# Linear attention with random features: one loop per 128-token tile, and the same work as a feature pass and an unrolled tile pass

## The diff under test

The block is written anew. What it does now:

- The norm is no block of its own: its instructions stand at the head of the same block's queues (`n_.vector`, `n_.tensor`, `n_.scales`, `copy_turned`), and the buffers are set to zero on POOL meanwhile.
- **A feature pass** over all tokens comes first, in groups of 512 tokens: `project` (one product of 512 columns for q or k), `square` on DVE, `map_features` (eight products with 32 rows each, part j of the partitions into PSUM bank 4 + j, `lin` with `start`, `sq` on top), `exponentiate` (two Exp of 128x1024). Queries and keys of all tokens stay in `fv_feats`; there is no expanded `fv_qx`. The values go to `fv_values`, and POOL spreads them over a ring of three slots (`spread_values`).
- **A tile pass**, unrolled, all of sequence 0 and then all of sequence 1. `score` has 16 products for a tile, each with the 32 rows of one head and 128 columns, head h into bank 4 + h. `mask` is two instructions of 128x1024. `add_past` is 4 products of 128x128 with a state in which `own` (a 0/1 mask of each head's 32 partitions) has put zeros. The running state is summed in PSUM bank 0: `sum_state` has 16 products of 128*32 with 32 columns that add to it, and `renew_state` copies it out. No `sum_state` and no `turn_keys` for the last tile of a sequence, no `add_past` for the first.
- **The final norm** goes by parts that end at tiles 4, 8, 12, 14 and 16 (`ENDS`). Statistics, root and reciprocal of the first four parts stand between the tiles (`spread_of`, `take_root`, `invert`), their arithmetic is on POOL (`finish`, four TENSOR_TENSOR of up to 128x512), and DVE then measures x for the next block (`measure_final`). Only the last two tiles are left for DVE after the loop. `k.measured = True` makes the next block leave out its own measuring.

Of the long diff the core:

```diff
...
-        norm(k, load=load)
...
+        map_ps, proj_ps, v_bank = bank[4:8], bank[0:2], bank[2]
+        state_bank, sum_ps, tok_ps, key_ps = bank[0:4]
+        score_ps = bank[4:8]
+        tokens = lambda n: slice(n * P, (n + 1) * P)
+        group = lambda g: slice(g * 512, (g + 1) * 512)
+        part = lambda h: slice(h * M, (h + 1) * M)
+        LAST = CT - 1
+        turned = lambda n: n - n // CT
+        ENDS = (4, 8, 12, 14, 16)
+        BEGINS = (0,) + ENDS[:-1]
+        POOLED = len(ENDS) - 1
...
+            def spread_values(n):
+                pool.wait_ge(v_out.sem, v_out.at(n // GT + 1))
+                if n >= SLOTS:
+                    pool.wait_ge(sums.sem, sums.at(n - SLOTS + 2))
+                nc.gpsimd.tensor_copy(val[:, n % SLOTS, :, 0:D],
+                                      values[:, n, :].rearrange("p (h d) -> p h d", h=H)).then_inc(val_set.sem, 1)
+            def finish(i):
+                tiles = slice(BEGINS[i], ENDS[i])
+                shape = [P, ENDS[i] - BEGINS[i], P]
+                xs = k.xn[:, tiles, :]
+                pool.wait_ge(rstd_ready.sem, rstd_ready.at(i + 1))
+                nc.gpsimd.tensor_tensor(xs, xs, mv[:, tiles, 0:1].to_broadcast(shape), ALU.subtract)
+                nc.gpsimd.drain()
+                nc.gpsimd.tensor_tensor(xs, xs, gamma[:].unsqueeze(1).to_broadcast(shape), ALU.mult)
+                nc.gpsimd.drain()
+                nc.gpsimd.tensor_tensor(xs, xs, rstd[:, tiles].unsqueeze(2).to_broadcast(shape), ALU.mult)
+                nc.gpsimd.drain()
+                nc.gpsimd.tensor_tensor(k.x[:, tiles, :], k.x[:, tiles, :], xs, ALU.add).then_inc(final.sem, 1)
...
+            pool.wait_ge(n_.transposed.sem, n_.transposed.at(NG))
...
+            def map_features(i, g):
+                n = 2 * g + i
                 pe.wait_ge(squared.sem, squared.at(n + 1))
-                for i in range(2):
-                    pe.wait_ge(features.sem, features.at(2 * n))
-                    for j in range(2):
-                        ins = nc.tensor.matmul(map_ps[i][:, j * 2 * P:(j + 1) * 2 * P], projw[:, 2 * i + j, :],
-                                               qk[b][:, i, :, :].rearrange("p a n -> p (a n)"), start=True, stop=True)
-                    ins.then_inc(maps.sem, 1)
+                if n >= 1:
+                    pe.wait_ge(features.sem, features.at(n))
+                for w, of in enumerate((lin, sq)):
+                    for j in range(NGR):
+                        ins = nc.tensor.matmul(map_ps[j][:], projw[part(j), w, :], of[part(j), i, :], start=(w == 0),
+                                               stop=(w == 1), skip_group_check=True)
+                ins.then_inc(maps.sem, 1)
...
+            def score(n):
+                if n >= 1:
+                    pe.wait_ge(masked.sem, masked.at(n))
+                else:
+                    pe.wait_ge(features.sem, features.at(2 * NG))
                 for g in range(NGR):
                     for h in range(G):
+                        ins = nc.tensor.matmul(score_ps[h][:, tokens(g)], feats[part(h), 1, g, tokens(n)],
+                                               feats[part(h), 0, g, tokens(n)], start=True, stop=True)
+                ins.then_inc(scores.sem, 1)
...
+            def add_past(n):
+                pe.wait_ge(state_new.sem, state_new.at(turned(n)))
+                pe.wait_ge(sums_out.sem, sums_out.at(n))
+                for g in range(NGR):
+                    nc.tensor.matmul(sum_ps[:, tokens(g)], state[:, g, :, :].rearrange("p h v -> p (h v)"),
+                                     feats[:, 0, g, tokens(n)], start=(g == 0), stop=False, skip_group_check=True)
...
+            def sum_state(n):
+                m = turned(n)
+                pe.wait_ge(k_tok_out.sem, k_tok_out.at(m + 1))
+                if m:
+                    pe.wait_ge(state_new.sem, state_new.at(m))
                 for g in range(NGR):
+                    for h in range(G):
+                        ins = nc.tensor.matmul(state_bank[part(h), g * V:(g + 1) * V],
+                                               ktok[:, n % 2, g * P + h * M:g * P + (h + 1) * M],
+                                               val[:, n % SLOTS, g * G + h, :], start=(n % CT == 0 and g == 0), stop=True,
+                                               skip_group_check=True)
                 ins.then_inc(state_ps.sem, 1)
...
+            turn_keys(0)
+            score(0)
+            for n in range(NT):
+                if n + 1 < NT:
+                    score(n + 1)
+                if n >= 1:
+                    turn_attention(n - 1)
+                if n % CT:
+                    add_past(n)
+                add_tile(n)
+                if n >= 1:
+                    project_out(n - 1)
+                if n + 1 < NT and (n + 1) % CT != LAST:
+                    turn_keys(n + 1)
+                if n % CT != LAST:
+                    sum_state(n)
+                turn_sums(n)
+            turn_attention(NT - 1)
+            project_out(NT - 1)
...
+            def exponentiate(i, g):
+                act.wait_ge(maps.sem, maps.at(2 * g + i + 1))
+                for j in range(0, NGR, 2):
+                    ins = nc.scalar.activation(feats[:, i, j:j + 2, group(g)], k.banks[:, 4 + j:6 + j, :], ACT.Exp,
+                                               bias=log_scale[:, 0:1], scale=float(D) ** -0.5)
+                ins.then_inc(features.sem, 1)
...
+            def mask(n):
+                dve.wait_ge(scores.sem, scores.at(n + 1))
+                if n >= 2:
+                    dve.wait_ge(sums.sem, sums.at(n - 1))
+                for h in range(0, G, 2):
+                    ins = nc.vector.tensor_tensor(prod[:, n % 2, h:h + 2, :, :].rearrange("p h g n -> p (h g) n"),
+                                                  k.banks[:, 4 + h:6 + h, :].rearrange("p h (g n) -> p (h g) n", n=P),
+                                                  k.causal[:].unsqueeze(1).to_broadcast([P, 2 * NGR, P]), ALU.mult)
...
+            mask(0)
+            for n in range(NT):
+                if n + 1 < NT:
+                    mask(n + 1)
+                if n >= 1:
+                    read_output(n - 1)
+                for i in range(POOLED):
+                    if n == ENDS[i] + 1:
+                        invert(i)
+                if n % CT != LAST:
+                    renew_state(n)
+                if n >= 1:
+                    measure_output(n - 1)
+                for i in range(POOLED):
+                    if n == ENDS[i]:
+                        spread_of(i)
+                    if n == ENDS[i] + 3:
+                        measure_final(i)
+                divide(n)
+            measure_final(POOLED - 1)
+            read_output(NT - 1)
+            measure_output(NT - 1)
+            spread_of(POOLED)
+            invert(POOLED)
```

461 lines of the change are left out of this document (200 added, 261 removed).

## The program it belongs to

```
def softmax_kernel(x, proj):
    x = x * (1.0 / sqrt(x.shape[-1]))
    mapping = einsum('bhsd,md->bhsm', x, proj)
    correction = sum(x * x, axis=-1, keepdims=True) * 0.5
    return 1.0 / sqrt(proj.shape[0]) * exp(mapping - correction)

Q, K, V = split(x @ q_w + q_b), split(x @ k_w + k_b), split(x @ v_w + v_b)
qp, kp = softmax_kernel(Q, proj), softmax_kernel(K, proj)
# over the tokens of a sequence, in order:
ksum = ksum + k;  kv = kv + k[..., :, None] * v[..., None, :]
num = einsum('bhmd,bhm->bhd', kv, q);  den = einsum('bhm,bhm->bh', q, ksum)
attn = num / den
res = attn @ out_w + out_b + x
return gamma * (res - mu) * rsqrt(var + LN_EPS) + beta      # mu, var over the last axis
```

## Where the time went without the edit

| | us |
|---|---|
| median of 3 runs | 2425.98 |
| lowest and highest run | 2425.5, 2430.64 |
| the profiled execution, its own time | 2426.93 |
| its span in the trace | 2425.2 |
| PE busy, share of the span | 81% |
| DVE, ACT, POOL busy | 69%, 51%, 44% |

### Its profile

How to read it: one execution, slowest core, us unless ns; L and a number is a source line. 1 busy time by engine, 2 the same in 40 slices (tenths; PEclk the granted TensorE clock), 3 DMA queues, 4 the chain that set the end, 5 groups by cost and what they waited for, 6 DMA issues and landing times. The chain is left out here.

```text
span 2425.2 us, 37601 instructions
## 1 busy us (share of the span) xinstructions
PE 1963.6 (81%) x11855; PEld 1539.4 (63%) x11855; DVE 1666.0 (69%) x4439; ACT 1232.3 (51%) x2326; POOL 1062.6 (44%) x935
## 2 busy tenths in 40 slices
PE   4777759994777769986998998987993679998845
PEld 3666646663666658854887786666883457776634
DVE  4888844447888867657766865766666656766575
ACT  3676746654767645543555554334552245665321
POOL 3999960003999946530554654001551321111013
PEclk9999979996999969986998999998996879999877
DMA  3000000000000000001000000000000000000000
GB/s 114 1 0 0 0 16 1 0 0 1 0 0 0 0 1 1 1 5 56 1 1 1 1 1 28 1 0 9 1 1 0 0 27 1 2 2 16 5 0 18
DMA packets 15358, 18.90 MB, mean 8 GB/s; under 512 B 2113, under 2 KB 12929, under 8 KB 15105
## 3 DMA queue, kind: packets, MB, share of 16 engines
q1 hardware_dynamic: 15232, 17.35, 2.3%
HBM read 16.30 MB, written 1.05 MB: 7 GB/s over the span
## 5 line engine op out<-in xcount | busy, mean ns | idle before, releaser
L992 POOL TENSOR_TENSOR unit_hid_low<-unit_hid,unit_hid_high 128x512 fp32r<-128x512 f32 x272 | 351.6, 1293 | 328.9 <-ACT unit_hid_high L1170 328.3
L788 DVE SCALAR_TENSOR_TENSOR pk_chosen<-bank,pk_least,pk_sums 128x1024 f32<-128x1024 f32 x256 | 324.4, 1277 | 40.7 <-issue 14.4
L668 ACT COPY pk_sums<-bank 128x1024 f32<-128x1024 f32 x256 | 259.1, 1013 | 159.9 <-PE bank L557 159.5
L463 POOL TENSOR_TENSOR pk_chosen<-pk_chosen 128x1024 f32<-128x1024 f32 x128 | 302.6, 2375 | 2.8 <-DVE pk_chosen L788 2.4
L557 PE MATMUL bank<-pk_pick,pk_sim_both 128*128 128x512 f32 x512 | 190.3, 454 | 132.8 <-DVE pk_chosen L788 131.8
L1045 PE MATMUL bank<-unit_x_high,units_high 128*128 128x512 f32 x544 | 219.5, 404 | 0.0
L1046 PE MATMUL bank<-unit_x_low,units_high 128*128 128x512 f32 x544 | 218.6, 402 | 0.0
L1047 PE MATMUL bank<-unit_x_high,units_low 128*128 128x512 f32 x544 | 218.3, 401 | 0.0
L557 PEld LDWEIGHTS bank<-pk_pick,pk_sim_both 128*128 128x128 f32 x512 | 79.4, 195 | 188.1 <-DVE pk_chosen L788 179.0
L1170 ACT CAST unit_hid_high<-unit_hid 128x512 fp32r<-128x512 f32 x272 | 167.0, 614 | 39.1 <-DVE unit_hid L1297 19.9
L1163 ACT ACTIVATE unit_gact<-bank,units_small 128x512 f32<-128x512 f32 x136 | 93.5, 688 | 127.0 <-PE bank L1047 126.1
(11 more groups left out here) (395 smaller groups left out, 4807.0 us busy)
## 6 DMA issues: line engine op xcount, KB each, us to landing
raw<-in_geglu_units SPq DMA_DIRECT2D x3, 774.0 KB, 6.5
raw<-in_swiglu_units SPq DMA_DIRECT2D x3, 768.0 KB, 7.9
dh_w<-in_de_w SPq DMA_DIRECT2D x1, 1024.0 KB, 6.4
out_x<-x_res SPq DMA_DIRECT2D x1, 1024.0 KB, 5.1
raw<-in_geglu_units SPq DMA_DIRECT2D x1, 967.5 KB, 10.5
raw<-in_swiglu_units SPq DMA_DIRECT2D x1, 960.0 KB, 10.3
pk_down<-in_pk_downT SPq DMA_DIRECT2D x1, 512.0 KB, 5.3
pk_up<-in_pk_up SPq DMA_DIRECT2D x1, 512.0 KB, 6.5
```

Of the source, the lines that this page charges most:

```text
L463: nc.gpsimd.tensor_tensor(chosen[:, 2 * c, :], chosen[:, 2 * c, :], chosen[:, 2 * c + 1, :], ALU.add).then_inc(paired.sem, 1)
L668: nc.scalar.copy(sums_sb[:, b, :].rearrange("p (e n) -> p e n", e=2), sums_ps[:, 2 * b:2 * b + 2, :]).then_inc(sums_out.sem, 1)
L788: nc.vector.scalar_tensor_tensor(chosen[:, h, :].rearrange("p (e n) -> p e n", e=2), sums_ps[:, 2 * b:2 * b + 2, :], least2[:, odd, h:h + ...
L992: nc.gpsimd.tensor_tensor(hid_low[:, i % HB, :], hid[:, i % HB, :], hid_high[:, i % HB, :].bitcast(FP32), ALU.subtract).then_inc(hidden.se ...
```

## Timing with the edit

The edit saved 3.0% of the run time.

The changed kernel takes 2353.6 us, median of 4 runs (2351.8 to 2357.78), where the kernel before took 2426.6 beside it (2425.5 to 2430.64). The ratio is 0.970, 95% interval 0.969 to 0.972. The prediction was 2351, so the forecast case held. The profiled execution took 2352.1, with a span of 2350.4.

The account below looks back on a forecast made before the run. PE bounded the old loop; then a ring through DVE and PE would. First full tile at 391, tiles 87, norm's parts 5, tail to 490.7: 75.0 us off 2426.93, median 2351; 8-in-10 range 2338 to 2383.

Parts of the forecast that it names:

- the forecast case: Whole kernel: four row tiles at once, tiles 5.85 us apart; median 2351, own range 2342 to 2361, chance 50%.
- Price of small products: Scores and maps: four 32-row tiles run at once, 0.026 us a record; a score 1.01 us, a map 1.88.
- Rivals A: Scores and maps: row tiles overlap only two at a time, kernel 2375; chance 13%.
- D: Scores and maps: row tiles don't overlap at all, a map 7.5 us, a score 4.06, kernel 2437; chance 4%.
- Start: Norm and feature pass: features ready at 387, first full tile at 391, first square done under PE's cold projections.
- The ring: Tile pass: a chain from `sum_state` through DVE's state and quotient and back through PE sets a tile at 5.85 us.
- The norm's parts: Final norm's pieces on DVE between tiles: 6.7 us, of which 5 lengthen the tile pass.
- Rival B: Tile pass: PE is not fed fast enough; at 65 ns a record a tile takes 7.5 us, kernel 2372; chance 10%.
- Rival C: Tile pass: the ring is longer than its parts, about 6.7 us a tile, kernel 2363 to 2368; chance 15%.
- Rival E: Tile pass: renewing, dividing and the norm's parts hide, leaving PE's own 5.2 us a tile, kernel 2338; chance 8%.
- Clock: PE's granted clock in the tile pass: no reason seen for under 1.00, as PE stays busy nine tenths of the time.
- Tail: Block's end: L199 at 490.7, 8.2 us where 19.5 stood before, with `measure_final` waiting 1.1 for POOL.

Follow-up runs that it names:

- e1: The changed kernel with a tile's 16 score products ordered head by head, eight records of one head in a row: 2381.06 us, ratio 0.981.
- e5: The changed kernel with POOL's two large additions moved from the block's start to behind the last square: 2349.16 us, ratio 0.969.
- e4: The changed kernel with `divide` right behind `renew_state` in DVE's queue, ahead of the statistics and the norm's pieces: 2351.4 us, ratio 0.969.
- e3: The changed kernel with all of the final norm in one piece on DVE after the last tile: 2357.56 us, ratio 0.971.
- e11: The changed kernel with `divide` earlier, square from PSUM, early Exp table load, and three unread products in PE's wait for the first mask: 2342.5 us, ratio 0.965.
- e7: The changed kernel with the layer norm ahead put back into a block of its own: 2351.49 us, ratio 0.969.
- e2: The changed kernel with each map's products ordered row tile by row tile, `lin` and `sq` alternating: 2354.37 us, ratio 0.970.
- e9: The changed kernel with score products in pairs, two products (four records) of one head in a row: 2357.07 us, ratio 0.971.

## Looking back

### Why the prediction was right, and where its steps were not

The time came out inside the forecast's own range, and L199 at 489.81 where 490.7 stood. The mechanisms of the forecast case are those of the trace: row tiles four at once, maps and Exps in turn, a ring through DVE, a short tail. That it came within 1 us is luck, made of errors of both signs: the first full tile came 3.4 us late (394.42, predicted 391), the tile pass was 4.7 us shorter (to the end of the last `turn_sums`, 481.72; 87.3 us, predicted 92), the tail 0.4 longer (8.1, predicted 7.7).

- **Price of small products: right.** Four row tiles at once was taken, 0.026 us a record from the column tiles of the earlier trace rows. 32 records of a score took 1.17, predicted 1.08, and a map's sixteen 0.93 + 1.00 start to start (L1550 at 386.44 and 387.37, L1562 at 388.37), predicted 1.88. Rivals A (2.0 a score) and D (4.2) are out, and so are the 0.5 us more for a map and 0.3 more for a score by which the time would have been near 2360: it was 0.05 and 0.09. e1 adds the condition that the prediction lacked: this holds for an order in which no more than two to four records of a row tile stand in a row.
- **Start: wrong by +3.6, the step that failed most.** Features were ready at 390.6, not 387. The whole block began 0.7 later than the post that the prediction took over (340.04, not 339.3). The prediction had the first `square` end under PE's cold projections, at 0.69, and of POOL's work only the clearing beside it: the contention with POOL's additions was missed, though they stood in the diff. By e5 it costs 2.2 to the first map. The table load, 1.28 us, sat in the same place and was not in the sum either. Against these stands the clock: PE was granted 0.97 over 349.4 to 360.5, so that the first map took 2.0 (354.85 to 356.85) and not 3.1. The map cycle of 4.2 was nearly right (4.32, which is 0.8 over seven), ACT's Exps being what the next map waits for.
- **First score to second: right**, 3.75 us against 3.7.
- **The ring: mechanism right, size 5.85 against 5.22.** PE waits for L1756 in every settled tile. The terms, from one start to the next and with their handoff: `sum_state` 0.54 (predicted 0.95: the 0.6 taken between 0.25 and 1.01 plus an end of 0.27 was too much, 32 records of 32 columns took 0.39 start to start), state to quotient 1.31 (1.46), quotient 0.34 (0.37), `turn_attention` 0.17 (0.27), `add_past` 0.99 (0.89), `add_tile` 1.01 (1.01), `project_out` 0.33 (0.42), `turn_keys` 0.53 (0.49). The sum is 0.64 less, nearly two thirds of it from `sum_state`. e4 shows that the ring cost only 0.12 a tile over PE's own 5.10, where the prediction had 0.65.
- **The norm's parts: right in sum, 5 us.** From one L1594 to the next, tiles with a part on DVE are 5.92 and 6.13 (`spread_of`) and 6.62 (`measure_final`) instead of 5.22; e3 gives the parts 5.6 us on the tiles, of which about 1.0 is the last tile's low clock, against 9.7 saved in the tail.
- **Rival B (PE not fed fast enough): out.** 115 records in 5.22 us are 45 ns each, over the whole pass and not only in bursts. The Trainium skill, page "TensorE: Matmul & The Clock Gate", Part 1, has 62 ns for each MATMUL where the sequencer decodes in microcode, an estimated 7.1 us a tile; the 45 ns show that this bound does not hold in this program.
- **Rival C (longer ring): out**, the masks took 2.35 for two. **Rival E (PE's own 5.2, ring and parts hidden): out too.** Its tile time is what came, 5.22, but by chance: the ring was still there, only shorter than predicted, and the parts still cost their 5 us. What E describes comes nearest in e4, 5.10 a tile and 93.5 for the pass.
- **Clock: the prediction saw no reason for less than 1.00, wrong.** It was low behind PE's wait of 2.58 us for the first mask (second score 2.09, first L1594 1.73, and clock 0.85 over 390.6 to 402) and once more near the end (0.76 over 475 to 484, where L1582 took 1.91 and not 1.06). e11 puts 1.4 us on the first. The second costs up to 1.8 by e7, and is in three traces of twelve; e7 ran the same tile pass without it, so what decides it is open.
- **Tail: right.** The last L172 waited for POOL 0.91, predicted 1.1; L1823 and L1827 took 0.61 each on two tiles.

### What to carry to other kernels

Products with a short contraction (few rows of the array) are worth tiling over rows as well as over columns, but write the loops so that the row tile changes with every product or two. When elementwise work moves to POOL, look at which DVE instructions beside it take both inputs from SBUF: feed one of them from PSUM, or move POOL's work, before counting it as free. And when two engines pass a tile round in a ring, put on each engine's queue first what the other waits for; then see whether the engine's own sum is any shorter than the ring.

### What was not expected of the hardware

- A DVE multiplication of 128x512 with both inputs in SBUF waits for POOL's 128x2048 addition to end, then still takes about 0.55 us: 3.12 and 4.18 us instead of 0.69. The same with one input in PSUM takes 0.75, with POOL beside it. DVE's masks with one input in PSUM are at 2.35 for two beside POOL's parts as well.
- PE runs records of other row tiles past such as wait for their own (in e2 the four row tiles start within 0.05 us, with three more records of one row tile between each two in the program). Maps with `lin` and `sq` in turn for each row tile: no difference (1.17 and 1.09). Scores: two records of a row tile in a row 1.17, four 1.29, eight 2.81.
- Behind a wait of 2.6 us on PE the low level, 1.2 GHz, showed in eleven traces of eleven: a score of 1.17 took 1.91 to 2.10 there, e9's of 1.29 took 2.27 and e1's of 2.81 took 5.13. With products of 2.84 us in that wait (e11, one trace) it took 1.17. The wait isn't the only way to it: in e1 the level was low already in the score before the wait, and stayed for 26 us in which PE was busy 23.45.
